# Attention scores of a decoder block: one float32 matmul per head in place of matmuls on split operands

## The chip, the cores and the metric

The kernel runs on one NeuronCore of a Trainium2 chip. The metric is the device time in microseconds of one execution. TensorE is PE in the rows (PEld is its weight load), VectorE is DVE, ScalarE is ACT, GpSimd is POOL, SyncE is SP.

## The reference

One decoder block on x of (8, 128, 512), all in float32:

```
x = x + gelu(layernorm(x) @ ((w1 @ w2.T) * sparse_mask) + b2)
x = x + cross_attention(layernorm(x), ctx, ctx, mask)        # 32 query heads, 8 key/value heads, d = 128
x = x + qlora_ffn(layernorm(x))                              # 512 -> 1376 -> 512, rank 2
```

In the cross attention q and k are projected and rotated (rope), and then per head

```
raw    = q @ k.T / sqrt(128)
masked = raw + mask[b]
attn   = softmax(masked)
out    = (attn @ v) @ wo
```

The mask is an input of (8, 128, 128); it is loaded and added whatever it holds.

## The kernel before

Float32 operands of nearly all matmuls are split by hand: a high part is a copy to fp32r, the low part is the number minus the high part, and a product is three fp32r matmuls (high by high, low by high, high by low; the helper `three`, lines 265 to 267). The copy to the high part is ScalarE's, the subtraction GpSimd's (from SBUF) or VectorE's (from PSUM).

The attention part is a row of 64 slots. Slot n is the pair of key/value head n // 8 and batch n % 8, with four query heads (HG = 4) of 128 tokens. Slots 0 and 1 are written out, slots 2 to 49 run as three turns of a loop of 16, slots 50 to 65 are written out again. Each engine has its own `slot(n)`, and everything between them goes over semaphores. In slot n TensorE does, in this order: the scores of slot n; one projection tile of q or k for a later half (two tiles in every fourth slot, none from slot 59 on), 12 matmuls of 512 columns each; the four transposes of the probabilities of slot n - 1 (line 519); the output projection of slot n - 2 (12 matmuls of 512 columns); in slots 60 to 64 a transpose of the next norm's output (line 491); in every slot of an even key/value head the values (12 matmuls of 256 columns); and probabilities by values of slot n - 1 (3 matmuls of 512 columns).

Projection tiles hold k (e = 0) or one query head (e = 1 to 4) for half of the 1024 tokens, transposed. VectorE rotates them from PSUM (`rope`, lines 959 to 962) and GpSimd adds the two parts (line 1239), which leaves float32 tiles `qr` of 128 x 5 x 512, in two buffers. A half serves four slots.

Around the scores, per slot: ScalarE copies the slot's 128 x 640 of `qr` to the high part in `qs` (line 726), GpSimd subtracts it for the low part (line 1244). TensorE multiplies per head the high part of q by both parts of k (256 columns, line 506) and the low part of q by the high part of k (128 columns, line 508), so PSUM holds two tiles a head, in two banks for the four heads. VectorE adds the mask to the second tile (line 1048), splits the attention output of slot n - 2 (line 1036), adds both tiles and finds the maximum of a row with one custom instruction per head (line 1060), and negates the four maxima (line 1065). ScalarE takes the exponential with that bias and sums the rows (line 780), VectorE takes reciprocals (line 1082), GpSimd multiplies (line 1277). From slot 59 on VectorE splits the output ahead of the mask add. From slot 59 on it also carries the statistics of the next norm, from slot 60 its application, from slot 61 the split of its transposes.

Input DMAs are all issued by SyncE; the weight stream is one chunk of 256 KB at a time in a ring of four buffers. The feed-forward part follows slot 65.

Of the kernel before, what the change touches and what calls it, by code (L numbers as in the profile page):

```python
# [32 lines left out]
RANK = 2  # L33
LORA_SCALE = 0.5
STK = 96
LOWEST = -3.4e38

SLOTS = KV * B
TE = HG + 1
# [48 lines left out]
def decoder_block(nc, stream, x, mask, consts, spmask, b2, w1q, w3q, w2q, a_cols, bg_rows, bu_rows,  # L88
                  a2_cols, b2_rows, out):
    with ExitStack() as ctx:  # L90
# [3 lines left out]
        def sb(scope, name, shape, dt=F32):  # L94
            return scope.enter_context(nc.sbuf_tensor(name, shape, dt))
# [7 lines left out]
        mv = sb(ctx, "mv", [P, 3, B, 2])  # L103
        vep = sb(ctx, "vep", [P, 3, B])
        rstd = sb(ctx, "rstd", [P, 3, B])
        mx = sb(ctx, "mx", [P, 2, HG])
        nmx = sb(ctx, "nmx", [P, 2, HG])
        rs = sb(ctx, "rs", [P, 2, HG])
        rc = sb(ctx, "rc", [P, 2, HG])
        table_out = sb(ctx, "table_out", [P, 3])  # L110

        scores = ps[:, 0:2, :].rearrange("p a (h i k) -> p (a h) i k", h=2, i=2)
        ident = cst[:, 0:P]
        cosT, sinT = cst[:, P:2 * P], cst[:, 2 * P:3 * P]
        ones_raw = cst[0:2 * 32, 3 * P:4 * P]
# [38 lines left out]
        wo_l = sb(r3, "wo_l", [P, 2, HG, 512], F32R)  # L154
        qr = sb(r3, "qr", [P, 2, TE, HALF])
        rot = sb(r3, "rot", [P, 2, HALF])
        qs = sb(r3, "qs", [P, TE, 2, P], F32R)
        pr = sb(r3, "pr", [P, 2, HG, P])
        pT_h = sb(r3, "pT_h", [P, HG * P], F32R)
        pT_l = sb(r3, "pT_l", [P, HG * P], F32R)  # L160
# [76 lines left out]
        ymm, gel, x1d, ones_d, b2_hi, b2_lo = (sem("ymm"), sem("gel"), sem("x1d"), sem("ones_d"),  # L237
                                               sem("b2_hi"), sem("b2_lo"))
        tile_mm, rope_mul, rope_add = sem("tile_mm"), sem("rope_mul"), sem("rope_add")
        q_hi, q_lo = sem("q_hi"), sem("q_lo")  # L240
        mask_added = sem("mask_added")
        scored, masked, maxed, expd, recd, normd = (sem("scored"), sem("masked"), sem("maxed"),
                                                    sem("expd"), sem("recd"), sem("normd"))
        pT, pT_hid, pT_lod = sem("pT"), sem("pT_hid"), sem("pT_lod")
        vmm, v_hid, v_lod = sem("vmm"), sem("v_hid"), sem("v_lod")
        pv, o_hid, o_lod = sem("pv"), sem("o_hid"), sem("o_lod")
# [22 lines left out]
        def f(ap):  # L269

            return ap.bitcast(F32)
# [141 lines left out]
        def _(pe):  # L413
# [81 lines left out]
            def slot(n, turn=None):  # L495
                b, g = n % B, n // B
                if n < SLOTS:

                    pe.wait_ge(q_lo, at(n + 1, BODY, turn))
                    if n >= 1:  # L500
                        pe.wait_ge(masked, at(n, BODY, turn))
                    for h in range(HG):


                        dst = ps[:, h // 2, h % 2 * 2 * P:(h % 2 + 1) * 2 * P]
                        pe.matmul(dst, qs[:, 1 + h, 0, :], qs[:, 0].rearrange("p a c -> p (a c)"),  # L506
                                  start=True, stop=False)
                        mm = pe.matmul(dst[:, 0:P], qs[:, 1 + h, 1, :], qs[:, 0, 0, :],  # L508
                                       start=False, stop=True)
                    mm.then_inc(scored, 1)  # L510
                for t in tiles_of(n):
                    project(t, turn)
                if 1 <= n <= SLOTS:

                    pe.wait_ge(normd, at(n, BODY, turn))
                    if n >= 2:
                        pe.wait_ge(pT_lod, at(n - 1, BODY, turn))
                    for h in range(HG):
                        mm = pe.transpose(ps[:, 4, h * P:(h + 1) * P], pr[:, (n - 1) % 2, h, :], ident)  # L519
                    mm.then_inc(pT, 1)  # L520
                if n >= 2:

                    m = n - 2
                    pe.wait_ge(o_lod, at(m + 1, BODY, turn))
                    pe.wait_ge(chunk_lo, at(first_chunk(m // B + 1) - CH_A, CPT, turn))
                    if m >= 1:
                        pe.wait_ge(accd, at(m, BODY, turn))
                    for h in range(HG):
                        cols = slice(h * P, (h + 1) * P)
                        mm = three(pe, ps[:, 6, :], o_h[:, cols], o_l[:, cols],  # L530
                                   wo_h[:, (m // B) % 2, h, :], wo_l[:, (m // B) % 2, h, :],
                                   h == 0, h == HG - 1)
                    mm.then_inc(womm, 1)
                if TAIL + 2 <= n <= SLOTS:
                    transpose_c(n - TAIL - 2)
                if makes_values(n):

                    pe.wait_ge(chunk_lo, at(first_chunk(g) + WV + 2 - CH_A, CPT, turn))
                    if n >= 1:
                        pe.wait_ge(v_lod, at(value_count(n) - 1, VPT, turn))  # L540
                    cols = slice(b * S, (b + 1) * S)
                    for k in range(KC):
                        mm = three(pe, ps[:, 7, 0:2 * P], cT_h[:, k, cols], cT_l[:, k, cols],
                                   wv_h[:, k].rearrange("p g c -> p (g c)"),
                                   wv_l[:, k].rearrange("p g c -> p (g c)"), k == 0, k == KC - 1)
                    mm.then_inc(vmm, 1)
                if 1 <= n <= SLOTS:

                    m = n - 1
                    pe.wait_ge(pT_lod, at(m + 1, BODY, turn))  # L550
                    pe.wait_ge(v_lod, at(value_count(m), VPT, turn))
                    if m >= 1:
                        pe.wait_ge(o_lod, at(m, BODY, turn))
                    three(pe, ps[:, 5, :], *values_of(m), pT_h[:], pT_l[:], True, True).then_inc(pv, 1)
# [108 lines left out]
        def _(act):  # L663
# [54 lines left out]
                        act.wait_ge(x1d, b - 1)  # L718
                    act.activation(yb[:, b % 2, :], ps[:, 6 + b % 2, :], ACT.Gelu).then_inc(gel, 1)

            def split_q(n, turn):

                act.wait_ge(rope_add, at(TE * (n // 4) + TE, TPT, turn))
                if n >= 1:
                    act.wait_ge(scored, at(n, BODY, turn))
                act.copy(qs[:, :, 0, :], qr[:, (n // 4) % 2, :, (n % 4) * P:(n % 4 + 1) * P]).then_inc(q_hi, 1)  # L726

            def split_c(b):
                act.wait_ge(t3, b + 1)
                if b >= 4:  # L730
# [31 lines left out]
            def slot(n, turn=None):  # L762
# [5 lines left out]
                    act.copy(o_h[:], ps[:, 5, :]).then_inc(o_hid, 1)  # L768
                if TAIL + 3 <= n <= SLOTS:
                    split_c(n - TAIL - 3)  # L770
                if n + 1 < SLOTS:
                    split_q(n + 1, turn)
                if 1 <= n <= SLOTS:
                    split_p(n - 1, turn)
                if n >= TAIL + 3:
                    weights_hi(n)
                if n < SLOTS:
                    act.wait_ge(maxed, at(n + 1, BODY, turn))
                    for h in range(HG):
                        last = act.activation(pr[:, n % 2, h, :], pr[:, n % 2, h, :], ACT.Exp,  # L780
                                              bias=nmx[:, n % 2, h:h + 1], scale=1.0,
                                              accum_out=rs[:, n % 2, h:h + 1])
                    last.then_inc(expd, 1)
                if n == TAIL + 2:
# [57 lines left out]
                act.mul(v_s[:], ps[0:STK, 6, :], LORA_SCALE).then_inc(v3_hi, 1)  # L842

            load_table(ACT.Exp)
            split_q(0, None)
            for n in range(FIRST):
                slot(n)
            with act.Fori(0, TURNS) as turn:
# [35 lines left out]
        def _(dve):  # L884
# [60 lines left out]
            def rope(t, turn):  # L945
# [1 line left out]
                half, e = t // TE, t % TE  # L947
                dve.wait_ge(tile_mm, at(t + 1, TPT, turn))
                if half >= 2:
                    dve.wait_ge(q_lo, at(4 * half - 4, BODY, turn))  # L950
                if t >= 2:
                    dve.wait_ge(rope_add, at(t - 1, TPT, turn))
                src = ps[:, 2 + t % 2, :].rearrange("p (b s) -> p b s", b=4)
# [84 lines left out]
            def slot(n, turn=None):  # L1038
# [4 lines left out]
                if n < SLOTS:  # L1043

                    if n >= 2:
                        dve.wait_ge(pT, at(n - 1, BODY, turn))
                    dve.wait_ge(scored, at(n + 1, BODY, turn))
                    dve.tensor_tensor(pr[:, n % 2], scores[:, :, 1, :],
                                      maskq[:, b:b + 1, :].to_broadcast([P, HG, S]), ALU.add)\
                       .then_inc(mask_added, 1)  # L1050
                if 2 <= n < TAIL + 1:
                    dve.wait_ge(o_hid, at(n - 1, BODY, turn))
                if n < SLOTS:
                    dve.wait_ge(mask_added, at(n + 1, BODY, turn))
                if 2 <= n < TAIL + 1:
                    split_o(n - 2)
                if n < SLOTS:

                    for h in range(HG):
                        last = dve.tensor_tensor_reduce(pr[:, n % 2, h, :], scores[:, h, 0, :],  # L1060
                                                        pr[:, n % 2, h, :], 1.0, LOWEST, ALU.add, ALU.max,
                                                        mx[:, n % 2, h:h + 1])
                    last.then_inc(masked, 1)
                    dve.wait_ge(masked, at(n + 1, BODY, turn))
                    dve.tensor_scalar(nmx[:, n % 2, :], mx[:, n % 2, :], -1.0, None, ALU.mult)\  # L1065
                       .then_inc(maxed, 1)
                if n == SLOTS + 1:
                    split_sum(0)
                for t in tiles_of(n)[:-1]:
# [151 lines left out]
        def _(pool):  # L1221
# [17 lines left out]
                pool.tensor_tensor(qr[:, half % 2, e, :], qr[:, half % 2, e, :], rot[:, t % 2, :], ALU.add)\  # L1239
                    .then_inc(rope_add, 1)  # L1240

            def split_q(n, turn):
                pool.wait_ge(q_hi, at(n + 1, BODY, turn))
                pool.tensor_tensor(qs[:, :, 1, :], qr[:, (n // 4) % 2, :, (n % 4) * P:(n % 4 + 1) * P],  # L1244
                                   f(qs[:, :, 0, :]), ALU.subtract).then_inc(q_lo, 1)


            inverse_a(0)
            inverse_a(1)
# [2 lines left out]
            for b in range(B + LAG):  # L1252
# [11 lines left out]
                    chunk(c)  # L1264
                for t in early_tiles.get(b, []):
                    add_rope(t, None)
                    if t == TE - 1:
                        split_q(0, None)


            def slot(n, turn=None):
                if n + 1 < SLOTS:
                    split_q(n + 1, turn)
                if n < SLOTS:

                    pool.wait_ge(recd, at(n + 1, BODY, turn))
# [150 lines left out]
```

## Time and profile before

| what | before |
|---|---|
| three runs, median (lowest to highest) | 753.72 us (752.88 to 753.75) |
| profiled execution, from the first to the last instruction | 750.8 us |
| what the runs have beyond that span | 2.1 to 3.0 us |
| busy: PE / PEld / DVE / ACT / POOL | 710.5 / 584.9 / 594.1 / 348.9 / 458.8 us |

The profile gives the span of its execution and no whole time of its own; the runs are the measure for that. Busy time of TensorE is from modelled ends of pipelined matmuls, so the distance from one start to the next is the cost of a matmul, and the duration in a row is longer than that.

### The profile page before, as it was taken

The page shows a single profiled execution, that of the slowest core. Times are in us where ns is not written, and L with a number is a line of the kernel's source. Part 1 is how long each engine was busy: PE and PEld are TensorE (multiplying, and loading weights), DVE is VectorE, ACT ScalarE, POOL GpSimd, SP SyncE. Part 2 cuts the span into 40 slices and gives each one's busy share as a digit, 9 for nine tenths or more (in the row PEclk, how much of TensorE's full clock was granted, in tenths as well). Part 3 has the DMA queues.
Part 4 walks back from the last instruction along what each step waited for, and adds up shares of the span by engine and source line. Part 5 has one row for each costly group of instructions (what it writes and reads, how often), then busy time and mean ns, then how long its engine had stood idle before and what let it go on. Part 6 is the DMA issues. An engine that isn't in the chain of part 4 may idle for free. (4 is left out here: it accounts for less than half of the span.)

```text
span 750.8 us, 12089 instructions
## 1 busy us (share of the span) xinstructions
PE 710.5 (95%) x3624; PEld 584.9 (78%) x3624; DVE 594.1 (79%) x1432; ACT 348.9 (46%) x967; POOL 458.8 (61%) x363
## 2 busy tenths in 40 slices
PE   7899899999999999999999999999999998878896
PEld 5567788888888888887888888878888877655674
DVE  6877877778896777787967777888777789999976
ACT  4652345354545444445444445445444457634431
POOL 1788656565766464756755566677565546566642
PEclk9999999999999999999999999999999999999999
DMA  8532110111121010101100110021000051000011
GB/s 302 161 96 76 37 30 29 29 42 29 44 59 41 22 34 14 56 28 56 42 29 28 28 42 28 28 70 42 29 29 1 1 161 31 1 0 1 0 57 56
DMA packets 19631, 35.51 MB, mean 47 GB/s; under 512 B 2635, under 2 KB 3659, under 8 KB 19587
## 3 DMA queue, kind: packets, MB, share of 16 engines
q1 hardware_dynamic: 19587, 35.01, 15.4%
q8 instruction: 17, 0.28, 0.1%
q14 instruction: 27, 0.22, 0.1%
HBM read 32.91 MB, written 2.10 MB: 47 GB/s over the span
## 5 line engine op out<-in xcount | busy, mean ns | idle before, releaser
L1277 POOL TENSOR_TENSOR pr<-pr,rc 128x512 f32<-128x512 f32 x64 | 66.6, 1041 | 189.0 <-DVE rc L1082 189.0
L740 ACT CAST pT_h<-ps 128x512 fp32r<-128x512 f32 x64 | 37.6, 587 | 164.7 <-PE ps L519 164.7
L1244 POOL TENSOR_TENSOR qs<-qr,qs 128x640 fp32r<-128x640 f32 x64 | 100.5, 1570 | 21.8 <-ACT qs L726 21.5
L265 PE MATMUL ps<-wo_h,o_h 128*128 128x512 f32 x256 | 106.6, 416 | 6.0 <-DVE o_l L1036 6.0
L780 ACT ACTIVATE pr<-pr,nmx 128x128 f32<-128x128 f32 x256 | 99.8, 393 | 24.5 <-DVE nmx L1065 24.5
L1239 POOL TENSOR_TENSOR qr<-qr,rot 128x512 f32<-128x512 f32 x80 | 102.8, 1293 | 7.6 <-DVE rot L962 7.5
L265 PE MATMUL ps<-xT_h,wq_h 128*128 128x512 f32 x256 | 102.5, 400 | 0.8 <-DVE rot L962 0.6
L267 PE MATMUL ps<-xT_h,wq_l 128*128 128x512 f32 x256 | 100.4, 392 | 0.0
L267 PE MATMUL ps<-wo_h,o_l 128*128 128x512 f32 x256 | 100.3, 392 | 0.0
L266 PE MATMUL ps<-wo_l,o_h 128*128 128x512 f32 x256 | 100.3, 392 | 0.0
L266 PE MATMUL ps<-xT_l,wq_h 128*128 128x512 f32 x256 | 100.2, 391 | 0.0
L1013 DVE TENSOR_TENSOR pT_l<-ps,pT_h 128x512 fp32r<-128x512 f32 x64 | 44.0, 688 | 41.1 <-ACT pT_h L740 40.9
L726 ACT CAST qs<-qr 128x640 fp32r<-128x640 f32 x64 | 46.7, 730 | 38.4 <-POOL qr L1239 27.5
L506 PE MATMUL ps<-qs 128*128 128x256 f32 x256 | 62.3, 321 | 0.7 <-POOL qs L1244 0.7
L265 PEld LDWEIGHTS ps<-wo_h,o_h 128*128 128x128 f32 x256 | 48.1, 188 | 17.3 <-DVE o_l L1036 6.7
L959 DVE TENSOR_TENSOR qr<-ps,cst 128x512 f32<-128x512 f32 x80 | 55.2, 690 | 5.1 <-PE ps L267 3.9
L1060 DVE CUSTOM_DVE_ANT_0 pr<-ps,pr 128x128 f32<-128x128 f32 x256 | 58.6, 285 | 0.2
L267 PEld LDWEIGHTS ps<-wo_h,o_l 128*128 128x128 f32 x256 | 48.1, 188 | 11.4
L508 PE MATMUL ps<-qs 128*128 128x128 f32 x256 | 56.9, 222 | 0.0
L961 DVE TENSOR_TENSOR rot<-ps,cst 64x512 f32<-64x512 f32 x80 | 55.4, 693 | 1.1
L265 PEld LDWEIGHTS ps<-xT_h,wq_h 128*128 128x128 f32 x256 | 48.1, 188 | 10.4 <-issue 1.8
L267 PEld LDWEIGHTS ps<-xT_h,wq_l 128*128 128x128 f32 x256 | 48.0, 188 | 10.3
(166 smaller groups left out, 1825.3 us busy)
## 6 DMA issues: line engine op xcount, KB each, us to landing
stg<-in_stream SPq DMA_DIRECT2D x96, 256.0 KB, 2.6
xres<-in_x SPq DMA_DIRECT2D x8, 256.0 KB, 7.1
out<-ost SPq DMA_DIRECT2D x8, 256.0 KB, 2.0
spm<-in_spmask SPq DMA_DIRECT2D x1, 1024.0 KB, 8.3
g_raw<-in_w1q SPq DMA_DIRECT2D x1, 688.0 KB, 4.4
g_raw<-in_w3q SPq DMA_DIRECT2D x1, 688.0 KB, 6.6
bg_raw<-in_bg_rows SPq DMA_DIRECT2D x1, 516.0 KB, 8.0
bu_raw<-in_bu_rows SPq DMA_DIRECT2D x1, 516.0 KB, 9.8
```

The lines of the kernel that those rows point to most:

```text
L265: pe.matmul(dst, a_hi, b_hi, start=first, stop=False)
L266: pe.matmul(dst, a_hi, b_lo, start=False, stop=False)
L267: return pe.matmul(dst, a_lo, b_hi, start=False, stop=last)
L506: pe.matmul(dst, qs[:, 1 + h, 0, :], qs[:, 0].rearrange("p a c -> p (a c)"), start=True, stop=False)
L508: mm = pe.matmul(dst[:, 0:P], qs[:, 1 + h, 1, :], qs[:, 0, 0, :], start=False, stop=True)
L780: last = act.activation(pr[:, n % 2, h, :], pr[:, n % 2, h, :], ACT.Exp, bias=nmx[:, n % 2, h:h + 1], scale=1.0, accum_out=rs[:, n % 2, h: ...
L959: dve.tensor_tensor(qr[:, half % 2, e, :].rearrange("p (b s) -> p b s", b=4), src, table(0, DK, cosT), ALU.mult)
L961: dve.tensor_tensor(dst[0:h], src[h:DK], table(h, DK, sinT), ALU.mult)
L1060: last = dve.tensor_tensor_reduce(pr[:, n % 2, h, :], scores[:, h, 0, :], pr[:, n % 2, h, :], 1.0, LOWEST, ALU.add, ALU.max, mx[:, n % 2, ...
L1239: pool.tensor_tensor(qr[:, half % 2, e, :], qr[:, half % 2, e, :], rot[:, t % 2, :], ALU.add)\
L1244: pool.tensor_tensor(qs[:, :, 1, :], qr[:, (n // 4) % 2, :, (n % 4) * P:(n % 4 + 1) * P], f(qs[:, :, 0, :]), ALU.subtract).then_inc(q_lo, 1)
L1277: pool.tensor_tensor(pr[:, n % 2], pr[:, n % 2], rc[:, n % 2, :].rearrange("p (h a) -> p h a", a=1) .to_broadcast([P, HG, P]), ALU.mult).t ...
```

## The change

The copy and the subtraction that split q and k are gone, with `qs`, on ScalarE and on GpSimd. TensorE multiplies `qr` directly, one float32 matmul of 128 columns per head, and the four heads of a slot fill one PSUM bank; the two banks are used in turn. The mask add and the negation on VectorE are gone: the custom instruction of each head now takes the scores and the mask, and computes -1 times their sum and the minimum of a row, which is the negated maximum. The exponential takes the negated sum with scale -1. The waits follow: TensorE's scores wait for the rotated tiles and for the reduction of slot n - 2 instead of n - 1, ScalarE's exponential for the reduction, the rotation for the scores of the slots that read the buffer.

```
-        scores = ps[:, 0:2, :].rearrange("p a (h i k) -> p (a h) i k", h=2, i=2)
+        scores = ps[:, 0:2, :].rearrange("p a (h k) -> p a h k", h=HG)
...
-                    pe.wait_ge(q_lo, at(n + 1, BODY, turn))
-                    if n >= 1:
-                        pe.wait_ge(masked, at(n, BODY, turn))
+                    pe.wait_ge(rope_add, at(TE * (n // 4) + TE, TPT, turn))
+                    if n >= 2:
+                        pe.wait_ge(masked, at(n - 1, BODY, turn))
+                    cols = slice((n % 4) * P, (n % 4 + 1) * P)
                     for h in range(HG):
-                        dst = ps[:, h // 2, h % 2 * 2 * P:(h % 2 + 1) * 2 * P]
-                        pe.matmul(dst, qs[:, 1 + h, 0, :], qs[:, 0].rearrange("p a c -> p (a c)"),
-                                  start=True, stop=False)
-                        mm = pe.matmul(dst[:, 0:P], qs[:, 1 + h, 1, :], qs[:, 0, 0, :],
-                                       start=False, stop=True)
+                        mm = pe.matmul(scores[:, n % 2, h, :], qr[:, n // 4 % 2, 1 + h, cols],
+                                       qr[:, n // 4 % 2, 0, cols], start=True, stop=True)
...
-            def split_q(n, turn):                                   (ScalarE)
-                act.wait_ge(rope_add, at(TE * (n // 4) + TE, TPT, turn))
-                if n >= 1:
-                    act.wait_ge(scored, at(n, BODY, turn))
-                act.copy(qs[:, :, 0, :], qr[:, (n // 4) % 2, :, (n % 4) * P:(n % 4 + 1) * P]).then_inc(q_hi, 1)
...
-                    act.wait_ge(maxed, at(n + 1, BODY, turn))
+                    act.wait_ge(masked, at(n + 1, BODY, turn))
...
-                                              bias=nmx[:, n % 2, h:h + 1], scale=1.0,
+                                              bias=nmx[:, n % 2, h:h + 1], scale=-1.0,
...
-                    dve.wait_ge(q_lo, at(4 * half - 4, BODY, turn))
+                    dve.wait_ge(scored, at(4 * half - 4, BODY, turn))
...
-                    dve.tensor_tensor(pr[:, n % 2], scores[:, :, 1, :],
-                                      maskq[:, b:b + 1, :].to_broadcast([P, HG, S]), ALU.add)\
-                       .then_inc(mask_added, 1)
                 if 2 <= n < TAIL + 1:
                     dve.wait_ge(o_hid, at(n - 1, BODY, turn))
-                if n < SLOTS:
-                    dve.wait_ge(mask_added, at(n + 1, BODY, turn))
-                if 2 <= n < TAIL + 1:
                     split_o(n - 2)
                 if n < SLOTS:
                     for h in range(HG):
-                        last = dve.tensor_tensor_reduce(pr[:, n % 2, h, :], scores[:, h, 0, :],
-                                                        pr[:, n % 2, h, :], 1.0, LOWEST, ALU.add, ALU.max,
-                                                        mx[:, n % 2, h:h + 1])
+                        last = dve.tensor_tensor_reduce(pr[:, n % 2, h, :], scores[:, n % 2, h, :],
+                                                        maskq[:, b, :], -1.0, HIGHEST, ALU.add, ALU.min,
+                                                        nmx[:, n % 2, h:h + 1])
                     last.then_inc(masked, 1)
-                    dve.wait_ge(masked, at(n + 1, BODY, turn))
-                    dve.tensor_scalar(nmx[:, n % 2, :], mx[:, n % 2, :], -1.0, None, ALU.mult)\
-                       .then_inc(maxed, 1)
...
-            def split_q(n, turn):                                   (GpSimd)
-                pool.wait_ge(q_hi, at(n + 1, BODY, turn))
-                pool.tensor_tensor(qs[:, :, 1, :], qr[:, (n // 4) % 2, :, (n % 4) * P:(n % 4 + 1) * P],
-                                   f(qs[:, :, 0, :]), ALU.subtract).then_inc(q_lo, 1)
```

## Rows read from the trace of the kernel before

**Rows 1.** The page, busy time and the granted TensorE clock in 40 slices.
```profile
PE 710.5 (95%) x3624; PEld 584.9 (78%) x3624; DVE 594.1 (79%) x1432; ACT 348.9 (46%) x967; POOL 458.8 (61%) x363
...
PEclk9999999999999999999999999999999999999999
```

**Rows 2.** Busy by stretch: from:to, length, PE, PEld, DVE, ACT, POOL (instructions), clock, DMA.
```profile
80.00:100.00 20.00, 17.96 (x104) 15.14 (x103) 16.09 (x48) 8.80 (x29) 15.38 (x12) 1.00 0.11 28
100.00:600.00 500.00, 497.54 (x2663) 423.56 (x2662) 387.50 (x1029) 236.42 (x731) 311.73 (x246) 1.00 0.12 34
...
611.90:644.10 32.20, 28.19 (x152) 22.10 (x150) 30.27 (x96) 21.94 (x61) 18.20 (x18) 1.00 0.30 86
```

**Rows 3.** Waits of TensorE, 60 to 110 us: total, times, longest.
```profile
PE ps L265 <- DVE pT_l L1013: 1.2, 1, 1.2
...
PE ps L506 <- POOL qs L1244: 0.7, 1, 0.7
```

**Rows 4.** Waits of TensorE, 110 to 600 us.
```profile
PE ps L265 <- DVE o_l L1036: 2.5, 5, 0.7
```

**Rows 5.** Waits of TensorE, 600 to 660 us.
```profile
PE ps L265 <- DVE o_l L1036: 3.4, 5, 1.0
PE ps L519 <- POOL pr L1277: 1.4, 2, 0.8
```

**Rows 6.** TensorE in order of time, a slot's scores: start, duration, line, shapes.
```profile
405.94 0.28 PE L506 MATMUL ps<-qs 128*128 128x256 f32 x1
406.06 0.22 PE L508 MATMUL ps<-qs 128*128 128x128 f32 x1
...
406.81 0.45 PE L265 MATMUL ps<-xT_h,wq_h 128*128 128x512 f32 x1
407.09 0.40 PE L266 MATMUL ps<-xT_l,wq_h 128*128 128x512 f32 x1
407.32 0.40 PE L267 MATMUL ps<-xT_h,wq_l 128*128 128x512 f32 x1
```

**Rows 7.** TensorE in order of time, the four transposes of a slot.
```profile
409.63 0.60 PE L519 MATMUL ps<-cst,pr 128*128 128x128 f32 x4
409.98 0.48 PE L265 MATMUL ps<-wo_h,o_h 128*128 128x512 f32 x1
410.30 0.40 PE L266 MATMUL ps<-wo_l,o_h 128*128 128x512 f32 x1
```

**Rows 8.** TensorE, first of a slot's twelve value matmuls, and the matmul behind them.
```profile
403.81 0.28 PE L265 MATMUL ps<-wv_h,cT_h 128*128 128x256 f32 x1
...
405.24 0.40 PE L265 MATMUL ps<-pT_h,ve_h 128*128 128x512 f32 x1
```

**Rows 9.** VectorE by line, 100 to 600 us: count, busy us, mean ns, idle before.
```profile
L1048 DVE TENSOR_TENSOR pr<-ps,maskq 128x512 f32<-128x512 f32 x55 | 37.7, 686 | 10.1 <-PE ps L508 5.4 <-issue 4.7
L1065 DVE TENSOR_SCALAR nmx<-mx 128x4 f32<-128x4 f32 x54 | 31.5, 584 | 1.9
```

**Rows 10.** GpSimd and VectorE in order of time, around 409 us.
```profile
408.41 1.57 POOL L1244 TENSOR_TENSOR qs<-qr,qs 128x640 fp32r<-128x640 f32 x1
...
409.37 0.64 DVE L1065 TENSOR_SCALAR nmx<-mx 128x4 f32<-128x4 f32 x1
```

**Rows 11.** VectorE in order of time, a round of the tail and the next negation.
```profile
632.37 0.68 DVE L1036 TENSOR_TENSOR o_l<-ps,o_h 128x512 fp32r<-128x512 f32 x1
632.96 0.68 DVE L1048 TENSOR_TENSOR pr<-ps,maskq 128x512 f32<-128x512 f32 x1
...
634.65 0.83 DVE L1065 TENSOR_SCALAR nmx<-mx 128x4 f32<-128x4 f32 x1
...
639.32 0.68 DVE L1036 TENSOR_TENSOR o_l<-ps,o_h 128x512 fp32r<-128x512 f32 x1
...
641.61 0.17 DVE L1065 TENSOR_SCALAR nmx<-mx 128x4 f32<-128x4 f32 x1
```

**Rows 12.** The page, costliest groups, GpSimd's subtraction.
```profile
L1244 POOL TENSOR_TENSOR qs<-qr,qs 128x640 fp32r<-128x640 f32 x64 | 100.5, 1570 | 21.8 <-ACT qs L726 21.5
```

More of the change, by code:

```diff
@@ L35 @@
 STK = 96
-LOWEST = -3.4e38
+HIGHEST = 3.4e38
 SLOTS = KV * B
@@ L105, in decoder_block @@
         rstd = sb(ctx, "rstd", [P, 3, B])
-        mx = sb(ctx, "mx", [P, 2, HG])
         nmx = sb(ctx, "nmx", [P, 2, HG])
@@ L156, in decoder_block @@
         rot = sb(r3, "rot", [P, 2, HALF])
-        qs = sb(r3, "qs", [P, TE, 2, P], F32R)
         pr = sb(r3, "pr", [P, 2, HG, P])
@@ L239, in decoder_block @@
         tile_mm, rope_mul, rope_add = sem("tile_mm"), sem("rope_mul"), sem("rope_add")
[L240 to L243, printed above, removed]
+        scored, masked, expd, recd, normd = (sem("scored"), sem("masked"), sem("expd"), sem("recd"),
+                                             sem("normd"))
         pT, pT_hid, pT_lod = sem("pT"), sem("pT_hid"), sem("pT_lod")
@@ L719, in _ @@
                     act.activation(yb[:, b % 2, :], ps[:, 6 + b % 2, :], ACT.Gelu).then_inc(gel, 1)
-            def split_q(n, turn):
-                act.wait_ge(rope_add, at(TE * (n // 4) + TE, TPT, turn))
-                if n >= 1:
-                    act.wait_ge(scored, at(n, BODY, turn))
-                act.copy(qs[:, :, 0, :], qr[:, (n // 4) % 2, :, (n % 4) * P:(n % 4 + 1) * P]).then_inc(q_hi, 1)
             def split_c(b):
@@ L770, in slot @@
                     split_c(n - TAIL - 3)
-                if n + 1 < SLOTS:
-                    split_q(n + 1, turn)
                 if 1 <= n <= SLOTS:
@@ L844, in _ @@
             load_table(ACT.Exp)
-            split_q(0, None)
             for n in range(FIRST):
@@ L1240, in add_rope @@
                     .then_inc(rope_add, 1)
-            def split_q(n, turn):
-                pool.wait_ge(q_hi, at(n + 1, BODY, turn))
-                pool.tensor_tensor(qs[:, :, 1, :], qr[:, (n // 4) % 2, :, (n % 4) * P:(n % 4 + 1) * P],
-                                   f(qs[:, :, 0, :]), ALU.subtract).then_inc(q_lo, 1)
             inverse_a(0)
@@ L1266, in _ @@
                     add_rope(t, None)
-                    if t == TE - 1:
-                        split_q(0, None)
             def slot(n, turn=None):
-                if n + 1 < SLOTS:
-                    split_q(n + 1, turn)
                 if n < SLOTS:
```

## The prediction

> **What bounds the kernel now.** I read the busy table and the slices first, then busy time by stretch, then the waits of TensorE alone, and last the order of instructions on TensorE, VectorE and GpSimd inside single slots. The reader should see in the first that TensorE is busy for 95% of the span and at its full level (2.4 GHz, granted 0.9 to 1.0) throughout [rows 1]. A busy share of pipelined matmuls proves little by itself, so the stretches matter more. From 100 to 600 us TensorE is idle for 500.00 - 497.54 = 2.5 us, VectorE for 112 us and GpSimd for 188 us [rows 2]: in the steady loop TensorE's own work sets the pace, and what VectorE, ScalarE or GpSimd lose there costs nothing. Two stretches differ. From 80 to 100 us (the first slots) TensorE is idle 2.0 us. From 611.90 to 644.10 us it is idle 4.0 us of 32.2 while VectorE is busy 30.3 [rows 2]. These are slots 59 to 63, which have no projection left, and there VectorE sets the pace. Behind them (644.10 to the end) lies the feed-forward part, which the change doesn't touch; it starts when the slots are through, so time won or lost ahead of it passes straight to the end.
>
> The waits name the causes. In the first slots TensorE waits 1.2 us for the low part of the probabilities and 0.7 us for the split of q and k [rows 3]. In the loop it waits only for the low part of the attention output, 2.5 us in 5 waits [rows 4], and in the tail 3.4 us for the same and 1.4 us for the normalised probabilities [rows 5].
>
> **Part 1, the scores on TensorE.** Removed per head: one 256-column and one 128-column fp32r matmul, each with its own weight load. In slot order the first starts at 405.94 and the next matmul of another kind at 406.81, whose successor comes after 0.28 instead of the usual 0.23 us: the block costs 0.87 + 0.05 = 0.92 us, 0.23 us a head [rows 6]. At 2.4 GHz its 384 columns are 160 ns, so the rest is the two weight loads that such short matmuls can't cover, about 115 ns a pair of load and matmul. The four float32 transposes of 128 columns cost the same: 0.35 us to the next start and 0.10 us of delay behind it (0.32 instead of some 0.23), 0.45 / 4 = 113 ns each [rows 7]. And twelve 256-column matmuls with a load each take 405.24 - 403.81 = 1.43 us, 0.12 each [rows 8].
>
> Added per head: one float32 matmul of 128 columns. No row shows a float32 matmul that multiplies; the transposes only move data. Bounds: below, the same size and type as a transpose, 113 ns a head. Above, four such passes with a weight load each, 4 x 113 = 452 ns. Between these I go by the kernel's own arithmetic. The old pair computes high x high, high x low and low x high, three 128-column products. A float32 operand of which nothing is dropped has two such parts on both sides, so four products, 512 columns or 213 ns at 2.4 GHz. If the hardware loads the weights once for each of their two parts, that is two matmuls of 256 columns' work, 2 x 0.12 = 0.24 us a head [rows 8]. This is my value. Against the old 0.23 it costs 10 ns a head, 0.04 us a slot, 64 x 0.04 = 2.6 us. If a weight load stood bare beside the 213 ns, it would be 213 + 113 = 326 ns; with all hidden, 213 ns, 4.3 us less than before over 256 heads.
>
> The Trainium skill, "FP8 and Floating Point Precision", TensorE Precision Notes, says that true FP32 takes four passes (H*H + H*L + L*H + L*L) where the reduced form reads the number cut to FP22. No run here shows it; by it alone the work is the 213 ns above. "Perfetto Trace Analysis", Engine Utilization, puts the output rate for FP32_LOW_HIGH at a half, which would fit two instructions of half rate, and again 0.24 us. [...]
>
> **Part 2, VectorE.** Removed per slot: the mask add over 512 elements, 686 ns, and the negation, 584 ns on average [rows 9]. The four custom instructions stay as they are (one PSUM and one second operand each), now with the mask in place of the added tile; I cost that at nothing. The negation is dear for four elements: it starts at 409.37 and ends at 410.01, just as GpSimd's subtraction of the q split ends (408.41 + 1.57 = 409.98) [rows 10]. It waits for that one, and both go. The Trainium skill, "SBUF — State Buffer", Who interferes with whom, states that a tensor_scalar in a 2-port mode and a GpSimd instruction lock each other out for the whole instruction; the trace agrees, 0.64 us here [rows 10] against 0.17 us where no GpSimd instruction ran [rows 11].
>
> So VectorE sheds up to 1.27 us a slot, 64 x 1.27 = 81 us in all. In the loop (slots 0 to 58) TensorE covers all of that; only the waits shrink. There the split of the attention output now goes ahead of the reductions with no mask add before it, some 0.7 us earlier, which is as long as the longest of the five waits: I book 2.5 us. In the first slots both waits shrink (the q split is gone, and the low part of the probabilities stands behind a mask add and a negation on VectorE): I book 2.0 us.
>
> In the tail, one VectorE round goes from the split at 632.37 to the next at 639.32, 6.95 us, with a mask add of 0.68 and a negation of 0.83 in it [rows 11]. Without them it is about 5.5. TensorE's work in such a slot is 0.92 + 2 x 0.45 (two sets of transposes) + 12 x 0.23 + 3 x 0.23 = 5.27 us, 4.82 in slot 59. The five slots then take at best 4.8 + 5.3 + 3 x 5.5 = 26.6 instead of 32.2 us, 5.6 less. I book 4.5, since in a tail slot the split of the output also waits for ScalarE's copy of it, which follows the last matmul of the slot before, and leaves TensorE a few tenths.
>
> **Part 3, ScalarE and GpSimd.** The copies and subtractions of q and k go, on GpSimd 100.5 us in all [rows 12]. Neither engine sets a pace, so that is worth nothing beyond part 2. No DMA is issued, moved or made to wait differently. The new waits of TensorE (rotated q and k of four slots ready, scores of two slots ago reduced) are looser than the old ones: the last rotated tile of a half is done a slot or more ahead, and the scores have two banks.
>
> **The sum.** The span is 750.8 us; the runs have 2.1 to 3.0 us more around it, the median 753.72. 753.7 - 2.0 (first slots) - 2.5 (loop) - 4.5 (tail) + 2.6 (scores) = 747.3. I predict 747.0.
>
> **The rivals.**
> (A) The forecast, a head between 0.21 and 0.26 us: 740 to 752 us. Chance 0.60.
> (B) Ends slower: float32 reloads the weights in every pass, 452 ns a head. The scores cost 0.89 us more a slot. Slots 0 to 58 are TensorE's, + 52.4; in the tail its work becomes 6.16 us a slot, five take 30.3 instead of 32.2. 753.7 - 4.5 + 52.4 - 1.9 = 800 us. For it: every short matmul in the trace runs at the pace of its weight load. It decides above about 0.26 us a head, where 256 x 0.035 eats the 9 us won. Chance 0.15.
> (C) One bare load, 326 ns a head: + 0.38 x 64 = 24.6, with the 9 won gives 769 us. Chance 0.12.
> (D) The waits don't go away. What VectorE gives back is met by the chain of ScalarE's copy, the split and the next projection of the output, so only a part of the 9 us is won: 752 to 756 us. For it: the tail slots already have two engines near their limit; against it: VectorE is busy without a break there and the two removed instructions lie in the middle. Chance 0.08.
> (E) The float32 matmul costs as little as a transpose, 113 ns: - 0.47 a slot, 59 x 0.47 = 27.7, 747.3 - 2.6 - 27.7 = 717 us. It would need the hardware to do more in less time than the split form. Chance 0.03; 0.02 is left for a head at 0.20 or less, 736 to 740.
>
> **How the numbers follow.** Faster by over 0.2% (about what this measurement can tell from no change) is below 752.2: A, E and the rest, 0.65. Within 0.2%: the lower part of D, 0.06. Slower: B, C and the upper part of D, 0.29. The range must take in C to hold eight in ten: 740 to 770 has A, D and C, 0.80; B and E are left out. The likeliest case by itself has 740 to 752.
>
> **What would show it.** Right: the start of one slot's scores to the next matmul's free pace at 0.96 us (0.85 to 1.04); no TensorE wait for the low part of the output between 100 and 600 us; the stretch of the last five scored slots at 27 to 28 us; the mean slot of the loop longer by 0.04 us or equal; no VectorE instruction there that ends with one of GpSimd. Wrong: a score block of 1.3 us (C) or 1.8 us (B), with more TensorE instructions or weight loads a head than one; tail slots still at 6.3 us (D). The forecast hangs on one price that the trace doesn't hold, and is wrong by 2.6 us for each 10 ns of it.

## The result, and the profile after

The changed kernel takes 739.63 us (median of 4 runs, 738.78 to 741.05) against 753.74 us (752.88 to 754.10) of the kernel before: ratio 0.982, 95% interval 0.980 to 0.983. Forecast were 747.0 us and a range of 740 to 770. The direction was right; the gain is 14.1 us where 6.7 were forecast, and the time lies 0.4 us below the range.

The span of the profiled execution went from 750.8 to 737.7 us, 13.1 less; the last 1.0 us of the 14.1 lies in what the runs have around that span (2.9 us before, 1.9 now), and what made it is open. The page, busy time of each engine after the change, answers to [rows 1]; then the score matmuls among the costliest groups (count, busy us, mean ns):

```profile
PE 704.4 (95%) x3624; PEld 584.0 (79%) x3624; DVE 515.2 (70%) x1304; ACT 302.6 (41%) x903; POOL 359.0 (49%) x299
...
L500 PEld LDWEIGHTS ps<-qr 128*128 128x128 f32 x512 | 66.9, 191 | 5.2
L500 PE MATMUL ps<-qr 128*128 128x128 f32 x512 | 67.4, 274 | 0.0
```

VectorE shed 78.9 us of busy time and GpSimd 99.8. TensorE still has 3624 matmuls and weight loads: each of the 256 float32 matmuls stands in the trace as two, with a load each. Busy time by stretch, the columns of [rows 2] (the last row goes from the scores of slot 59 to the last matmul of slot 63, as in [rows 2]: 28.7 us instead of 32.2):

```profile
80.00:100.00 20.00, 20.00 (x118) 17.39 (x117) 13.09 (x46) 8.58 (x34) 10.49 (x9) 1.00 0.11 27
100.00:600.00 500.00, 499.91 (x2699) 427.89 (x2698) 324.62 (x939) 197.27 (x678) 228.28 (x193) 1.00 0.12 34
602.95:631.65 28.70, 26.99 (x152) 22.24 (x150) 25.42 (x87) 19.51 (x57) 12.84 (x14) 1.00 0.36 95
```

TensorE has no idle time left in the first slots and 0.1 us in the loop. Its waits for the split of q and k and for the low parts of the probabilities and of the output [rows 3 and 4] are gone there. Now TensorE in order of time, the score block of one slot, against [rows 6] (x8 merges the eight instructions of four heads):

```profile
408.01 1.05 PE L500 MATMUL ps<-qr 128*128 128x128 f32 x8
408.82 0.47 PE L261 MATMUL ps<-xT_h,wq_h 128*128 128x512 f32 x1
409.13 0.39 PE L262 MATMUL ps<-xT_l,wq_h 128*128 128x512 f32 x1
409.36 0.39 PE L263 MATMUL ps<-xT_h,wq_l 128*128 128x512 f32 x1
```

The block costs 0.81 us to the next start and 0.08 of delay behind it (0.31 instead of 0.23), 0.89 us: 0.111 us a pair of load and matmul, 0.22 us a head. Before it was 0.92 by the same reading, 0.03 more. The steps below shrink by 0.05; where the other 0.02 lie was not located.

What a slot costs from end to end can be read from an instruction that every slot has once. I take ScalarE's copy of the transposed probabilities. Rows of the kernel before, a regular step first (9.03 us), then the three copies around slot 30:

```profile
401.23 0.59 ACT L740 CAST pT_h<-ps 128x512 fp32r<-128x512 f32 x1 [4.75 <-PE ps L519]
410.26 0.59 ACT L740 CAST pT_h<-ps 128x512 fp32r<-128x512 f32 x1 [2.52 <-PE ps L519]
...
344.47 0.59 ACT L740 CAST pT_h<-ps 128x512 fp32r<-128x512 f32 x1 [2.50 <-PE ps L519]
352.19 0.58 ACT L740 CAST pT_h<-ps 128x512 fp32r<-128x512 f32 x1 [1.92 <-PE ps L519]
363.25 0.59 ACT L740 CAST pT_h<-ps 128x512 fp32r<-128x512 f32 x1 [2.14 <-PE ps L519]
```

and the same copies after the change:

```profile
394.34 0.59 ACT L725 CAST pT_h<-ps 128x512 fp32r<-128x512 f32 x1 [6.21 <-PE ps L511]
403.31 0.59 ACT L725 CAST pT_h<-ps 128x512 fp32r<-128x512 f32 x1 [3.49 <-PE ps L511]
...
339.11 0.59 ACT L725 CAST pT_h<-ps 128x512 fp32r<-128x512 f32 x1 [3.48 <-PE ps L511]
346.62 0.59 ACT L725 CAST pT_h<-ps 128x512 fp32r<-128x512 f32 x1 [3.48 <-PE ps L511]
356.85 0.59 ACT L725 CAST pT_h<-ps 128x512 fp32r<-128x512 f32 x1 [6.20 <-PE ps L511]
```

The regular step shrank from 9.03 to 8.97 us, the two around slot 30 from 7.72 and 11.06 to 7.51 and 10.23. Read for all 64 copies, the gain falls apart as follows:

| where | gain in us | forecast |
|---|---|---|
| up to the third copy (100 to 110 us) | 2.2 | 2.0 (first slots) |
| slots 14, 30 and 46, two steps each | 3.1 | |
| the two steps where a new turn of the loop begins | 1.3 | |
| both, less 0.05 a step that is the next row's | 4.0 | 2.5 (loop) |
| all loop steps, 0.05 each (55 steps) | 2.7 | -2.6 (scores, a loss, over all slots) |
| the last six steps | 4.1 (37.13 to 33.08) | 4.5 (tail) |
| behind the last slot | 0.1 | 0 |

Two findings need experiments: why a float32 head costs 0.22 us and not 0.24, and what the waits of the loop were.

### The profile page after: what moved, and what is told of

Read it like the earlier page. It is cut to its first block and busy times, and to the rows that moved or that the text cites. A ratio compares the mean times of both kernels' runs of the same rounds, so it can differ in the third digit from the quotient of the medians.

```text
span 737.7 us, 11793 instructions
## 1 busy us (share of the span) xinstructions
PE 704.4 (95%) x3624; PEld 584.0 (79%) x3624; DVE 515.2 (70%) x1304; ACT 302.6 (41%) x903; POOL 359.0 (49%) x299
## 5 line engine op out<-in xcount | busy, mean ns | idle before, releaser
L261 PE MATMUL ps<-xT_h,wq_h 128*128 128x512 f32 x256 | 104.1, 407 | 0.8 <-DVE rot L944 0.7
L500 PEld LDWEIGHTS ps<-qr 128*128 128x128 f32 x512 | 66.9, 191 | 5.2
L500 PE MATMUL ps<-qr 128*128 128x128 f32 x512 | 67.4, 274 | 0.0
L1035 DVE CUSTOM_DVE_ANT_0 pr<-ps,maskq 128x128 f32<-128x128 f32 x256 | 58.5, 284 | 3.2 <-issue 3.2
L943 DVE TENSOR_TENSOR rot<-ps,cst 64x512 f32<-64x512 f32 x80 | 55.4, 692 | 1.1
L944 DVE TENSOR_TENSOR rot<-ps,cst 64x512 f32<-64x512 f32 x80 | 54.7, 684 | 1.1
L262 PEld LDWEIGHTS ps<-wo_l,o_h 128*128 128x128 f32 x256 | 48.3, 189 | 8.7
```

The costliest lines, as they stand in the source:

```text
L261: pe.matmul(dst, a_hi, b_hi, start=first, stop=False)
L262: pe.matmul(dst, a_hi, b_lo, start=False, stop=False)
L500: mm = pe.matmul(scores[:, n % 2, h, :], qr[:, n // 4 % 2, 1 + h, cols], qr[:, n // 4 % 2, 0, cols], start=True, stop=True)
L943: dve.tensor_tensor(dst[0:h], src[h:DK], table(h, DK, sinT), ALU.mult)
L944: dve.tensor_tensor(dst[h:DK], src[0:h], table(0, h, sinT), ALU.mult).then_inc(rope_mul, 1)
```

## Experiments

Chips differ by some tenths of a percent, so each run is read as a ratio to the kernel before, run beside it.

**1. The float32 matmul with 256 columns.**

```
-    scores = ps[:, 0:2, :].rearrange("p a (h k) -> p a h k", h=HG)
+    scores = ps[:, 0:2, :].rearrange("p a (h i k) -> p (a h) i k", h=2, i=2)
...
-    if n >= 2:
-        pe.wait_ge(masked, at(n - 1, BODY, turn))
+    if n >= 1:
+        pe.wait_ge(masked, at(n, BODY, turn))
...
-    mm = pe.matmul(scores[:, n % 2, h, :], qr[:, n // 4 % 2, 1 + h, cols],
-                   qr[:, n // 4 % 2, 0, cols], start=True, stop=True)
+    mm = pe.matmul(dst, qr[:, n // 4 % 2, 1 + h, cols], qr[:, n // 4 % 2, 0, pair],
+                   start=True, stop=True)            # dst: 256 columns of a head
```

> The changed kernel with 256 moving columns per score matmul instead of 128: the keys of two neighbouring batches, of which one is used; scores lie in half of each head's 256 columns, and TensorE waits for the reduction of slot n - 1 again. Everything else as after. Theory 1 (two instruction pairs a head, each bound by its weight load of 0.11 us, with both parts of the moving operand taken at two cycles a column): at 128 columns the columns just fit under the load (107 ns), at 256 columns each pair costs 213 + 10 ns, 0.45 us a head, + 0.92 us a slot: 739.6 + 54 = 794 us less some 2 in the tail. Rival (one cycle a column, only the load counts): a pair at 0.12 us as for the 256-column fp32r matmuls, + 0.07 us a slot, 744 us.

Measured 791.15 us, ratio 1.050 (1.047 to 1.052). TensorE in order of time, the block:

```profile
438.79 1.89 PE L502 MATMUL ps<-qr 128*128 128x256 f32 x8
440.32 0.58 PE L261 MATMUL ps<-xT_h,wq_h 128*128 128x512 f32 x1
440.74 0.39 PE L262 MATMUL ps<-xT_l,wq_h 128*128 128x512 f32 x1
```

1.53 + 0.19 us for eight pairs is 0.215 us each, 256 columns at two cycles of 2.4 GHz a column (0.213). So a float32 matmul is two instructions of two cycles a column, four cycles a column in all. "One cycle a column" is out. The Trainium skill, "FP8 and Floating Point Precision", TensorE Precision Notes, speaks of four passes for true FP32; by these rows the trace agrees, 0.215 x 2 us for 256 columns.

**2. The same matmul in two halves of 64 columns.**

```
+    for j in range(2):
+        keys = slice((n % 4) * P + j * 64, (n % 4) * P + (j + 1) * 64)
-    mm = pe.matmul(scores[:, n % 2, h, :], ..., qr[:, n // 4 % 2, 0, cols], ...)
+        mm = pe.matmul(scores[:, n % 2, h, j * 64:(j + 1) * 64], ..., qr[:, n // 4 % 2, 0, keys], ...)
```

> The changed kernel with each score matmul cut into two of 64 moving columns (same stationary head of q, half of the keys each), same result. Theory 1 (a pair of load and matmul is bound by its weight load, 0.111 us, at 128 columns already): sixteen pairs a slot instead of eight, + 0.89 us, 64 x 0.89 = 57 less 2 to 3 us that the tail hides: 794 us. Rival (at 128 columns a pair is bound by the two cycles a column, 107 ns, and a 64-column pair costs half of that): the block stays at 0.89 us: 740 to 743 us.

Measured 800.0 us, ratio 1.063 (1.060 to 1.065). The block, sixteen pairs:

```profile
444.85 1.89 PE L502 MATMUL ps<-qr 128*128 128x64 f32 x16
446.55 0.48 PE L261 MATMUL ps<-xT_h,wq_h 128*128 128x512 f32 x1
446.87 0.39 PE L262 MATMUL ps<-xT_l,wq_h 128*128 128x512 f32 x1
```

1.70 + 0.09 us, 0.112 each, the same as at 128 columns with half the columns to stream. So it is not the columns that set the 0.111 us of a pair. I take it for the price of the weight load, under which the columns fit until they cost more, as 128 float32 columns (107 ns) just do. No run here changes the size of a load, so that this floor is the load and not another fixed cost of a pair is argued. The Trainium skill, "TensorE: Matmul & The Clock Gate", LDWEIGHTS, puts a load of P columns at P / 1.2 ns, 107 for 128; the trace agrees within 5 ns. The kernel as a whole is 6 us slower than I expected: the first copy of the probabilities comes 2.5 us later than in the changed kernel, the steps at the loop's two turns are 1.0 and 1.5 us longer than like ones (10.90 and 11.42 against 9.89; see experiment 5), and the slots step by 0.92 us more instead of 0.89. It changes nothing in the verdict.

**3. VectorE's part alone: split parts, summed in one tile.**

```
+    mm = three(pe, scores[:, n % 2, h, :], qs[:, 1 + h, 0, :], qs[:, 1 + h, 1, :],
+               qs[:, 0, 0, :], qs[:, 0, 1, :], True, True)
```

with both `split_q` kept and the rest as in the changed kernel.

> VectorE's part of the change alone: scores from split parts as before, but as three fp32r matmuls of 128 columns per head summed into one tile, so that the mask goes into the reduction and mask add and negation are gone as in the changed kernel; the splits of q and k stay. Theory 1 (a short matmul costs its weight load of 0.111 us whatever its type): twelve pairs a slot, 1.33 us, against 0.89 for the eight of the changed kernel: 64 x 0.44 = 28 us less 1 to 2 us that the tail hides, 766 us. Rival (the block costs its columns, the same 384 a head as before): 740 to 743 us.

Measured 773.15 us, ratio 1.024 (1.022 to 1.027), worse than my 766 but far from the rival. The fp32r pairs follow one another after 0.11 us, like the float32 ones, though their 128 columns are only 53 ns at 2.4 GHz. Four of the twelve:

```profile
429.46 0.28 PE L263 MATMUL ps<-qs 128*128 128x128 f32 x1
429.57 0.28 PE L264 MATMUL ps<-qs 128*128 128x128 f32 x1
429.69 0.27 PE L265 MATMUL ps<-qs 128*128 128x128 f32 x1
429.80 0.27 PE L263 MATMUL ps<-qs 128*128 128x128 f32 x1
```

So the number of weight loads prices a block of short matmuls: 8 loads in the old block and 8 in the new, 12 here. In this form VectorE's part costs a third load a head; whether the split products can be summed into one tile more cheaply was not tried. That the slots step by 0.47 to 0.50 us more than in the changed kernel, rather than 0.44, explains 3 of the 7 us that I missed, the loop's turns 2.

**4. Float32 scores alone**, mask add, its place ahead of the output's split, and negation kept on VectorE.

```
+    dve.tensor_tensor(pr[:, n % 2], scores[:, n % 2],
+                      maskq[:, b:b + 1, :].to_broadcast([P, HG, S]), ALU.add).then_inc(mask_added, 1)
...
-    ..., maskq[:, b, :], -1.0, HIGHEST, ALU.add, ALU.min, nmx[:, n % 2, h:h + 1])
+    ..., pr[:, n % 2, h, :], 0.5, LOWEST, ALU.add, ALU.max, mx[:, n % 2, h:h + 1])
+    dve.tensor_scalar(nmx[:, n % 2, :], mx[:, n % 2, :], -1.0, None, ALU.mult).then_inc(maxed, 1)
```

> The float32 scores alone: the split of q and k on ScalarE and GpSimd is gone and the scores are one float32 matmul per head, but VectorE keeps its mask add, its order (mask add ahead of the split of the output in the loop) and its negation. The scores enter the sum twice and the sum is halved, so the mask counts half. Theory 1 (the float32 pair of parts is bound by two weight loads a head, some 0.05 us a slot cheaper than the old block, and the waits of the loop come from the mask add standing ahead of the split): 64 x 0.05 = 3 us from the scores, about 1 us in the first slots, 1 us in the tail from a negation that no longer waits for GpSimd, the four or five loop waits stay: 748.5 us, 747 to 751. Rival (a head costs the predicted 0.24 us and all the gain is VectorE's): 753.7 + 2.6 - 2 = 754.

Measured 745.06 us, ratio 0.989 (0.987 to 0.990): 3 us better than I expected, and some six tenths of the whole gain without taking an instruction from VectorE. The steps around slot 30, from the copies of the transposed probabilities:

```profile
340.76 0.59 ACT L727 CAST pT_h<-ps 128x512 fp32r<-128x512 f32 x1 [3.48 <-PE ps L513]
348.29 0.59 ACT L727 CAST pT_h<-ps 128x512 fp32r<-128x512 f32 x1 [3.48 <-PE ps L513]
358.53 0.59 ACT L727 CAST pT_h<-ps 128x512 fp32r<-128x512 f32 x1 [6.20 <-PE ps L513]
```

7.53 and 10.24 us, as in the changed kernel, though the mask add still stands ahead of the split. My theory that the mask add made these waits is wrong. What is gone in both is GpSimd's subtraction, and with it the long negations. VectorE by line, 100 to 600 us, against [rows 9]:

```profile
L1048 DVE TENSOR_SCALAR nmx<-mx 128x4 f32<-128x4 f32 x55 | 12.5, 227 | 1.9
```

It takes 227 ns on average instead of 584, with the same four elements. TensorE's two waits for the low part of the output that are left in the loop (1.4 us) fall at the two places where a new turn begins.

**5. The negation alone, and the same with the loop written out.**

```
-    pr[:, n % 2, h, :], 1.0, LOWEST, ALU.add, ALU.max, mx[:, n % 2, h:h + 1])
+    pr[:, n % 2, h, :], -1.0, HIGHEST, ALU.add, ALU.min, nmx[:, n % 2, h:h + 1])
-    dve.tensor_scalar(nmx[:, n % 2, :], mx[:, n % 2, :], -1.0, None, ALU.mult).then_inc(maxed, 1)
...   second kernel, also, on TensorE, ScalarE, VectorE and GpSimd:
-    with dve.Fori(0, TURNS) as turn:
-        for n in loop_slots:
-            slot(n, turn)
+    for n in range(FIRST, FIRST + BODY * TURNS):
+        slot(n)
```

> The kernel before with one part alone: the reduction gives the negated maximum by scale -1 and minimum, the negation on VectorE is gone; split scores and mask add stay. Theory 1: nothing in the loop, where the waits are for the split of the output ahead of the negation; in the tail some 2 us and in the first slots under 1 us: 751 us, 750 to 752.5. Rival (the negation, held up by GpSimd, is what starves TensorE in the loop too): 4 us more of gain, 747.

> The kernel before without the negation (as in the run e3), and with the loop of three turns of 16 slots written out for TensorE, ScalarE, VectorE and GpSimd. The e3 run lost 2.9 and 6.0 us at slots 18 and 34, where a new turn begins and VectorE sits up to 4.9 us with nothing to wait for but its next instruction. Theory 1 (it is the jump back of the loop): both go, and what the missing negation brings shows, 3.0 us at slots 14, 30 and 46, 1.2 in the first slots, 0.5 in the tail, and 1.5 that the kernel before lost at the two jumps: 747.5 us, 746 to 749. Rival (the lost time is the negation's or the slot's own, or instruction reading costs as much in straight code): 752 to 755.

With the loop: 754.50 us, ratio 1.001 (0.999 to 1.002), no gain at all, and runs that scatter from 751.9 to 755.8. Written out: 745.30 us, ratio 0.987 (0.985 to 0.989), 2 us better than expected. In both, the steps at slots 14, 30 and 46 are the regular ones. Step by step the first kernel gained 1.6 us up to the third copy, 2.8 at the three slots and 2.2 in the last six steps, and lost 7.4 where a turn of the loop begins and 0.7 behind the last slot. The second gained the same 2.2 us in the last six steps, where I had expected 0.5. VectorE's waits, 100 to 600 us, that no other engine ends: total, times, longest, for the kernel with the loop

```profile
DVE pr L1048 <- issue: 9.4, 2, 4.9
```

and for the one written out

```profile
DVE qr L957 <- issue: 0.3, 1, 0.3
```

With the loop, VectorE's first instruction of a turn stood up to 4.9 us with nothing to wait for but itself. TensorE paid 2.9 and 6.0 us for it (steps of 14.69 and 17.74 us against 11.75). The kernel before has 4.7 us of such time at the two turns together and lost 0.9 and 0.6 us to it; the changed kernel has more of it (o_l 4.9 and pr 3.2 us) and lost 0.3. Its VectorE has more idle time to catch up in (175 us instead of 112 in the loop), which would explain that, but no run tests it.

**6. The order alone**: the output's split ahead of the mask add in the kernel before (a one-element add carries a wait).

```
+    if 2 <= n < TAIL + 1:
+        dve.wait_ge(o_hid, at(n - 1, BODY, turn))
+        split_o(n - 2)
     dve.tensor_tensor(pr[:, n % 2], scores[:, :, 1, :], ... , ALU.add).then_inc(mask_added, 1)
```

> The kernel before with one thing changed: in the loop VectorE splits the output of slot n - 2 ahead of the mask add of slot n, as it does in the tail already; a one-element add stands where the split was (some 0.1 us a slot more on VectorE). Theory 1: the waits of TensorE for the output's low part in the loop go, which cost 4 us from slot to slot though their idle time sums to 2.5: 749.7 us, 749 to 751. Rival A (they cost what the idle time says): 751.2. Rival B (the wait is for something else, ScalarE's copy or the reading of chunks): 753.7.

Measured 752.36 us, ratio 0.998 (0.997 to 1.000). Slots 14, 30 and 46 keep their long steps (7.77 and 11.05 us at the first), only those at the loop's turns shrink (12.06 and 11.75 us, before 12.68 and 12.37). The order is worth 1.2 us at the turns and nothing more.

**7. The unused splits put back into the changed kernel.**

```
+    act.copy(qs[:, :, 0, :], qr[:, (n // 4) % 2, :, ...]).then_inc(q_hi, 1)
+    pool.tensor_tensor(qs[:, :, 1, :], qr[...], f(qs[:, :, 0, :]), ALU.subtract).then_inc(q_lo, 1)
```

> The changed kernel with the copy and the subtraction that split q and k put back on ScalarE and GpSimd, their result unused. Theory 1 (the splits are hidden in the loop, and it was the negation waiting behind GpSimd's subtraction that cost three waits of 1 us; with the negation gone nothing on VectorE waits for GpSimd): within 1 us of the changed kernel, 740.0 us, 739 to 741. Rival (freeing ScalarE and GpSimd is a gain of its own, as the run with float32 scores alone, 8.8 us faster with mask add and negation kept, might say): 743 or more.

Measured 742.27 us, ratio 0.984 (0.983 to 0.986), span 739.3. That is between the two expectations. All loop steps are those of the changed kernel; the last six take 34.05 instead of 33.08 us. So ScalarE's and GpSimd's relief is worth nothing in the loop once the negation is gone, and about 1 us in the tail. The stretch behind the last copy is 1.0 us longer too, with nothing of the edit in it, and the runs differ by 2.6 us where the spans differ by 1.6; both stay open.

**8. Candidates for a faster kernel.** The changed kernel with the loop written out (the edit of experiment 5), and that with the third norm's application moved to GpSimd:

```
-    apply_norm(xn3[:, b % 2, :], 2, b).then_inc(xnd, 1)                                (VectorE)
+    pool.tensor_scalar(xn3[:, b % 2, :], xres[:, b, :], mv[:, 2, b, 0:1],
+                       rstd[:, 2, b:b + 1], ALU.subtract, ALU.mult).then_inc(xnd, 1)    (GpSimd)
```

> The changed kernel with the same loop written out, a candidate for a faster one. Theory 1: at the two jumps the changed kernel loses 0.3 us more than in a like slot (11.71 and 12.03 against 11.70 us), so it gains that at most: 739.3 us, 738.5 to 740. Rival (reading straight code from memory is dearer than the loop): above 741.

> A candidate for a faster kernel: the changed kernel with the loop written out, and with the application of the third norm (subtract the mean, multiply) moved from VectorE to GpSimd, right behind the power that GpSimd computes for it. Theory 1 (VectorE sets the pace of the slots from 59 on and of the feed-forward part's start, and each of these applications costs it 0.46 us, two of them 1.3 to 1.9 us more as they wait for GpSimd): six rounds give 2.5 us and the two others 2 to 3: 735 us, 733.5 to 738. Rival (GpSimd takes over 1.5 us for it and the norm comes late, so TensorE waits for the transposes' input): 740 or more.

Measured 739.35 us, ratio 0.980 (0.979 to 0.981), and 737.72 us, ratio 0.980 (0.978 to 0.982), both in the ranges that I expected. The changed kernel has 0.982 (0.980 to 0.983). The intervals overlap, so neither is shown to be faster. By the profiled spans they are 737.2 and 735.6 us against 737.7. The second gained 2.2 us behind the slots. The 2.5 us that I expected in them didn't come: the last six steps take 33.4 us against 33.1 with the loop written out alone, though VectorE is less busy, so something else sets them by then. GpSimd needs 2.08 us for what took VectorE 0.54 when nothing held it up:

```profile
615.72 2.08 POOL L1249 TENSOR_SCALAR xn<-xres,mv,rstd 128x512 f32<-128x512 f32 x1
```

## Why the prediction was right in direction and wrong in size

**The scores: the mis-sized term.** "Two matmuls of 256 columns' work, 2 x 0.12 = 0.24 us a head", + 2.6 us. The count was right: two weight loads, four products, 512 columns' time. The price was not. I took 0.12 us from value matmuls of 256 columns and 0.23 us for the old head, and subtracted two nearly equal numbers read from different shapes. A price nearer to the measured 0.111 us was in the same rows: the transposes, also float32 with 128 columns, at 113 ns a pair [rows 7]. Eight such pairs are 0.90 us against the old block's 0.92, a small gain in place of the loss. Measured is 0.22 us a head and 0.05 us a slot less than before, 2.7 us gained over the loop's 55 steps instead of 2.6 lost. This is 5.3 of the 7.4 us between forecast and result. Both blocks have eight loads; why the old one costs 115 ns a pair and the new one 111 isn't shown. Where weight loads set the pace, the number of loads times the price of a load of the same shape is a safer reading than the difference of two block times.

**The loop's waits: right place, wrong size and partly wrong cause.** Forecast 2.5 us, measured 4.0. The profile's 2.5 us in 5 waits [rows 4] counts idle time after modelled ends; from step to step the same places cost 4.4 us. And of "the split goes some 0.7 us earlier" only the gain at the turns can come from the order: experiment 6 gave 1.2 us there, of the 1.3 in the changed kernel, where the missing mask add and negation may play a part too. The gain at slots 14, 30 and 46 (3.1 us, 2.8 without the 0.05 a step) comes from the end of the negation that stood behind GpSimd's subtraction. This is the kernel before in order of time around TensorE's wait there:

```profile
343.57 0.69 DVE L1036 TENSOR_TENSOR o_l<-ps,o_h 128x512 fp32r<-128x512 f32 x1
...
344.86 1.56 POOL L1244 TENSOR_TENSOR qs<-qr,qs 128x640 fp32r<-128x640 f32 x1
...
345.14 1.30 DVE L1065 TENSOR_SCALAR nmx<-mx 128x4 f32<-128x4 f32 x1
...
351.09 0.68 DVE L1048 TENSOR_TENSOR pr<-ps,maskq 128x512 f32<-128x512 f32 x1
351.88 0.69 DVE L1036 TENSOR_TENSOR o_l<-ps,o_h 128x512 fp32r<-128x512 f32 x1
...
352.63 0.50 PE L265 MATMUL ps<-wo_h,o_h 128*128 128x512 f32 x1 [0.47 <-DVE o_l L1036]
...
353.15 1.57 POOL L1244 TENSOR_TENSOR qs<-qr,qs 128x640 fp32r<-128x640 f32 x1
353.44 1.30 DVE L1065 TENSOR_SCALAR nmx<-mx 128x4 f32<-128x4 f32 x1
...
354.78 0.40 ACT L780 ACTIVATE pr<-pr,nmx 128x128 f32<-128x128 f32 x1 [2.01 <-DVE nmx L1065]
```

The negation takes 1.30 us and ends with the subtraction (346.44 and 346.42). The exponential starts late for it, then the reciprocal and GpSimd's multiplication, so GpSimd's next subtraction meets the next negation again (354.74 and 354.72). VectorE's round, from split to split, is 8.31 us here (343.57 to 351.88), where TensorE's slot is 7.56. So VectorE falls back by 0.75 us a slot, until the split comes too late and TensorE waits at 352. Taking away either of the two (experiments 4 and 5) takes away the wait, and the subtraction alone, put back without the negation, does not bring it back (experiment 7). The prediction saw that pair [rows 10] but booked its end to the first slots and the tail alone, and gave the loop's waits to the place of the mask add.

**The first slots and the tail: right in size, the tail in part by luck.** 2.2 for 2.0 us, 4.1 for 4.5. That VectorE set the pace of the tail and how much of its round would go came out as worked: from split to split it is 5.56 us (621.36 to 626.92) where "about 5.5" was said. But about 1 us of the 4.1 comes from ScalarE and GpSimd (experiment 7), which "part 3" put at nothing. The five slots take 28.7 us, above the 27 to 28 named as a sign of being right.

**The signs and the rivals.** The score block (0.89 us, 0.85 to 1.04 was named) and the missing wait for the output's low part came out; "the mean slot of the loop longer by 0.04 us or equal" did not, it is shorter. "More TensorE instructions or weight loads a head than one" was named as a sign of B or C, but there are two of each, as the forecast's own working had it. A, the forecast's case, has the head's price inside its 0.21 to 0.26, but the time lies 0.4 us under its lower end: the scores (5.3 us), the loop's waits (1.5) and 1.0 us outside the span all missed to the same side. B and C asked for more loads or bare ones, 452 and 326 ns a head; the 512 instructions and 0.111 us a pair exclude both. D (the gains don't arrive) and E (113 ns a head) are excluded by the 10.3 us gained at the waits and the 0.22 us.

## What to carry to other kernels

In both types tried here (fp32r and float32, with 128 x 128 weights) a matmul of up to 128 columns cost one weight load, so count loads: one float32 matmul of 128 columns is two of them, a hand split into three products is two or three, and the split's work on the other engines comes on top. When a tiny instruction of VectorE ends exactly with a long one of GpSimd, see what waits for it: here either half's removal freed the chain. Read a wait's price from the step between like instructions, not from the idle time, and look at the steps where a loop turns before a small edit inside the loop is judged.

## What the runs showed of the hardware that I had not expected

A float32 matmul is two instructions in the trace, each with a weight load, at two cycles of 2.4 GHz a column (0.215 us at 256 columns) and never under 0.111 us (64 and 128 columns). An edit that takes one four-element instruction out of a loop's body can lengthen VectorE's stop at the loop's turn from 2.5 to 4.9 us, and at the two turns cost TensorE 8.9 us instead of 1.5, 7.4 more, which is over the 6.6 us it gives elsewhere in the slots; in straight code the longest such stop was 0.3 us. Why the stop's length varies wasn't settled.
